# Scan stage: the router runs for two sequences at a time, and X is summed with the expert results on TensorE

## The edit

Three things are done. First, the router of the scan stage works on groups: six pairs of sequences (0 to 11), then the last four singly. For a pair, each small VectorE instruction covers eight tiles instead of four; the normalised rows are written, transposed and turned in two halves of four tiles. A group is begun when its last sequence has been added to X, so the router's code is absent from every other sequence up to the twelfth, and its scatters are spread over the eight states that follow and eight of the next sequence. Second, `gather` sums X itself and the two expert rows in TensorE (three matmuls of 128x512 instead of two), and ScalarE copies the sum to X (`take`, now in its program at n = 1) where VectorE added the sum to X. VectorE's statistics of that sequence begin at n = 2 instead of n = 1. Third, several parts sit at other state numbers.

```diff
-        R = Router(st, k, False, lambda b: psR[:, :], lambda b: psR[:, 0:4 * EXPERTS], lambda b: psR[:, 256:])
+        pairs = [[s, s + 1] for s in range(0, BATCH - 4, 2)] + [[s] for s in range(BATCH - 4, BATCH)]
+        R = Router(st, k, False, None, lambda b: psR[:, 0:2 * ST * EXPERTS], lambda b: psR[:, 256:], [len(one) * ST for one in pairs], ring=True)
+        ended = lambda s: sum(one[-1] <= s for one in pairs)
+        ends = {one[-1]: g for g, one in enumerate(pairs)}
+        END = len(pairs) - 1
...
                     pe.wait_ge(emptied, s * 4 - 2)
-                G.pe(nc, pe, s, s % 2, s // 2, psR)
+                pe.wait_ge(G.arrived[s % 2], s // 2 * 16 + 16)
+                at_least(pe, G.taken, s)
+                nc.tensor.matmul(psR[:, :], k.ident[:, :], four(s), start=True, stop=False)
+                nc.tensor.matmul(psR[:, :], k.ident[:, :], G.store[:, s % 2, :, 0:D], start=False, stop=False)
+                nc.tensor.matmul(psR[:, :], k.ident[:, :], G.store[:, s % 2, :, D:], start=False, stop=True).then_inc(G.summed, 1)
...
                     if dt == 1:
                         pe.wait_ge(G.taken, min(s + 2, BATCH))
                         at_least(pe, added, s - 1)
-                        at_least(pe, R.counted, s - 2)
+                        at_least(pe, R.counted, ended(s - 3))
...
+            def turn_rows(s, g, h):
+
+                if h == 0:
+                    pe.wait_ge(added, s + 1)
+                    pe.wait_ge(mixed, min(s + 3, BATCH) * DT)
+                    at_least(pe, R.rowed, g)
+                else:
+                    pe.wait_ge(R.turned, R.half(g, 0))
+                R.pe_flip_half(nc, pe, g, g % 2, h, psR)
+
+            def logits(g):
+                pe.wait_ge(R.turned, R.half(g, len(pairs[g]) - 1))
+                for h in range(len(pairs[g])):
+                    R.pe_logits_half(nc, pe, g, g % 2, h)
+
+            def places(s, g):
                 pe.wait_ge(added, min(s + 2, LAST))
-                R.pe_2(nc, pe, s, s % 2)
+                R.pe_2(nc, pe, g, g % 2)
...
-                    if n == 4 and older:
-                        places(s - 2)
+                    if n == 5 and placing is not None:
+                        places(s - 2, placing)
...
-                    if n == (10 if after else 8) and before:
-                        logits(s - 1)
+                    if n == (10 if after else 8) and due is not None:
+                        turn_rows(s - 1, due, 0)
                     if n == 10 and after:
                         steps(s + 1, 1)
-                    if n == (11 if after else 9) and before:
-                        R.pe_1b(nc, pe, s - 1, 1 - b)
+                    if n == 11 and due is not None and len(pairs[due]) > 1:
+                        turn_rows(s - 1, due, 1)
+                    if n == (12 if after else 9) and due is not None:
+                        logits(due)
...
+            def take(s):
+                act.wait_ge(G.summed, s + 1)
+                nc.scalar.activation(four(s), psR[:, :], ACT.Copy).then_inc(G.taken, 1)
+
...
+            take(0)
+            take(1)
             N.act_root(nc, act, 0)
...
-                    if n == 1 and older:
-                        R.act_back(nc, act, s - 2)
+                    if n == 1 and later:
+                        take(s + 2)
+                    if n == 1 and placing is not None:
+                        R.act_back(nc, act, placing, range(ST))
+                    if n == 3 and placing is not None and len(pairs[placing]) > 1:
+                        R.act_back(nc, act, placing, range(ST, 2 * ST))
...
-                    if n == (9 if after else 7) and before:
-                        R.act_rows(nc, act, s - 1, 1 - b, (s - 1) // 2)
+                    if n == 8 and later:
+                        normal(s + 2)
+                    if n == (9 if after else 7) and due is not None:
+                        R.act_rows_half(nc, act, due, due % 2, 0)
                     if n == 10 and after:
                         size(s + 1, 0)
-                    if n == (10 if after else 8) and before:
-                        R.act_1(nc, act, s - 1, 1 - b)
+                    if n == (10 if after else 8) and due is not None:
+                        R.act_turn_half(nc, act, due, 0, psR)
                     if n == 10 and after:
                         size(s + 1, 1)
                         soften(s + 1)
+                    if n == 11 and due is not None and len(pairs[due]) > 1:
+                        R.act_rows_half(nc, act, due, due % 2, 1)
+                        R.act_turn_half(nc, act, due, 1, psR)
                     if n == 12 and after:
                         lengthen(s + 1)
-                    if n == (12 if after else 10) and before:
-                        R.act_2(nc, act, s - 1)
...
+                    if n >= 8 and s - 2 in ends:
+                        R.pool_one(pool, ends[s - 2], ends[s - 2] % 2, n - 8)
+                    if n < 8 and s - 3 in ends and len(pairs[ends[s - 3]]) > 1:
+                        R.pool_one(pool, ends[s - 3], ends[s - 3] % 2, n + 8)
...
+            def stats(s):
+                dve.wait_ge(G.taken, s + 1)
+                return N.dve_stats(nc, chain, s)
...
+                before, after, later = there(s - 1), there(s + 1), there(s + 2)
+                due, placing = ends.get(s - 1), ends.get(s - 2)
                 for n in range(NB):
                     state(s, n)
                     if n == 1 and before:
                         gated(s - 1, 1 - b)
-                    if n == 1 and later:
-                        take(s + 2)
-                        small.begin(N.dve_stats(nc, chain, s + 2))
+                    if n == 2 and later:
+                        small.begin(stats(s + 2))
                     if n == 3 and before:
                         add(s - 1)
-                        small.begin(R.norm.dve_stats(nc, chain, s - 1))
-                    if n == 4 and later:
+                    if n == 3 and due is not None:
+                        small.begin(R.norm.dve_stats(nc, chain, due))
+                    if n == 6 and later:
                         small.begin(normalize(s + 2))
-                    if n == 5 and older:
-                        small.begin(R.dve_2c(nc, dve, chain, s - 2, b))
-                    if n == (7 if after else 5) and before:
-                        small.begin(R.dve_0(nc, dve, chain, s - 1, 1 - b, (s - 1) // 2))
-                    if n == (12 if after else 10) and before:
-                        small.begin(R.dve_2a(nc, dve, chain, s - 1, 1 - b))
+                    if n == 6 and placing is not None:
+                        small.begin(R.dve_2c(nc, dve, chain, placing, placing % 2))
+                    if n == (7 if after else 5) and due is not None:
+                        small.begin(R.dve_0(nc, dve, chain, due, due % 2, due // 2))
+                    if n == (13 if after else 10) and due is not None:
+                        small.begin(R.dve_2a(nc, dve, chain, due, due % 2))
                     if n == 13 and after:
                         correct(s + 1)
                     if n == 14 and after:
                         lengthen(s + 1)
-                    if n == (13 if after else 11) and before:
-                        small.begin(R.dve_2b(nc, dve, chain, s - 1, 1 - b))
+                    if n == (14 if after else 11) and due is not None:
+                        small.begin(R.dve_2b(nc, dve, chain, due, due % 2))
```

More of the change, by code:

```diff
@@ L325, in act_turn_half @@
         act.wait_ge(self.flipped, self.half(s, h))
-        nc.scalar.activation(self.xnT[:, h * SEQ:(h + 1) * SEQ], psT[:, 0:SEQ], ACT.Copy).then_inc(self.turned, 1)
+        if self.first:
+            nc.scalar.activation(self.xnT[:, h * SEQ:(h + 1) * SEQ], psT[:, 0:SEQ], ACT.Copy).then_inc(self.turned, 1)
+        else:
+            nc.scalar.activation(self.xnT[:, h * SEQ:(h + 1) * SEQ], psT[:, 0:SEQ], ACT.Identity, scale=self.k.gamma[:, :], bias=self.k.beta[:, :]).then_inc(self.turned, 1)
     def pe_logits_half(self, nc, pe, s, b, h):
@@ L355, in act_rows, with act_back @@
         self.norm.act_apply(nc, act, self.rows(s, b), s).then_inc(self.normed, 1)
-    def act_back(self, nc, act, s):
+    def act_back(self, nc, act, s, tiles=None):
         n = self.norm
         t0, T = self.cut(s)
-        for j in range(T):
+        for j in tiles or range(T):
             x = rows_of(self.k.X, t0 + j)
@@ L1344, in scan_stage @@
         RA, RH, RP = 4, 4, 4
+        ST, NB = SEQ_TILES, STATES
         dA, H, HC = (sb(n, [P, r, DT, SEQ]) for n, r in (("dA", RA), ("H", RH), ("HC", RP)))
-        ST, NB = SEQ_TILES, STATES
         SKIP = 10
@@ L1366, in scan_stage, with four @@
         fronts = [psX[:, 0, :], psX[:, 1, :], ux[:, 0, :], ux[:, 1, :]], [psY[:, 0, :], psY[:, 1, :]]
+        def four(s):
+            return k.X[:, s * ST:(s + 1) * ST, :].rearrange("p a d -> p (a d)")
```

(61 more changed lines are left out.)

## The program it belongs to

```python
x = x + 0.5 * L1_ffn(layernorm(x))         # experts "c": top 2 of 8; their results are added in the scan stage
x = x + L1_attn(layernorm(x))              # the scan, below
x = x + 0.5 * L1_ffn(layernorm(x))         # experts "d": routed in the scan stage

def L1_attn(x):                            # per sequence: 512 tokens, 256 channels, 16 states
    xz = x @ W_in.T;  x, z = halves of xz
    xc = gate[0]*silu(conv1(x)) + gate[1]*silu(conv2(x))
    dt_low, B, C = split(xc @ W_x.T)       # 64, 16, 16
    delta = softplus(dt_low @ W_dt.T + b_dt)
    h[t] = exp(delta[t]*A) * h[t-1] + delta[t]*B[t]*xc[t];  y[t] = sum_n h[t,n]*C[t,n]
    return ((y + D*xc) * silu(z)) @ W_out.T

def L1_ffn(x):                             # routing: softmax of layernorm(x) @ gate_w, top 2, weights
    xn = layernorm(x)*gamma + beta         # the result is sum of the two weighted experts, plus x
```

## Baseline

| | before |
|---|---|
| time, median of 3 runs | 3130.24 us (3128.47 to 3140.60) |
| the profiled execution | time 3140.07 us, span 3138.3 us |
| first and last start of a scan's first half (L1813) | 1633.6 and 2752.4 us, x256 |
| busy in the span | PE 2463.4, DVE 2075.6, ACT 1590.0, POOL 1699.2 us |
| one sequence of the scan stage, 2200.20 to 2272.20 us | DVE 68.92, PE 63.94, POOL 48.05, ACT 44.75 us of 72.00, granted clock 0.93 |
| scans L1813 and L1815 | 1212 and 1195 ns each |
| products L1801 and L1806 | 681 and 691 ns each |

### Its profile

One profiled execution on the slowest core, in us unless ns is written; L12 is line 12 of the kernel. 1 busy time (PEld: TensorE's weight loads), 2 busy tenths in 40 slices (PEclk: granted clock), 3 DMA queues, 4 the chain that ended last, 5 costly groups with the idle time before them and its releaser, 6 DMA issues. The chain is left out here.

```text
span 3138.3 us, 49074 instructions
## 1 busy us (share of the span) xinstructions
PE 2463.4 (78%) x12952; PEld 1741.4 (55%) x12952; DVE 2075.6 (66%) x6083; ACT 1590.0 (51%) x3093; POOL 1699.2 (54%) x1349
## 2 busy tenths in 40 slices
PE   4239996884799744399978888888888889759991
PEld 4239994664699633399933333333343334349991
DVE  6414445775344455155539999999999999955553
ACT  3115554772455443155546666656666666425550
POOL 5745550455355447555515567666666667645551
PEclk9999997996899966699989999999999999979996
DMA  9147771211677532477724344443343344237775
GB/s 329 53 130 228 227 225 58 69 53 41 200 229 227 162 99 76 131 229 225 221 75 141 129 138 142 136 136 127 133 135 123 135 135 141 106 112 228 227 227 171
DMA packets 268819, 479.26 MB, mean 153 GB/s; under 512 B 37453, under 2 KB 181803, under 8 KB 268560
## 3 DMA queue, kind: packets, MB, share of 16 engines
q1 hardware_dynamic: 225280, 405.41, 42.6%
q0 software_dynamic: 34816, 68.00, 6.1%
q10 hardware_dynamic: 8592, 4.33, 0.5%
HBM read 383.22 MB, written 98.54 MB: 154 GB/s over the span
## 5 line engine op out<-in xcount | busy, mean ns | idle before, releaser
L1736 POOL TENSOR_TENSOR ssm_HC<-ssm_H,ssm_BC 128x1024 f32<-128x1024 f32 x255 | 599.8, 2352 | 415.3 <-DVE ssm_psX L1806 343.0
L1492 PE MATMUL ssm_psY<-ssm_HC,ident 128*128 128x512 f32 x1020 | 521.7, 637 | 113.0 <-POOL ssm_HC L1736 113.0
L1650 ACT ACTIVATE ssm_dA<-ssm_delta,A 128x511 f32<-128x511 f32 x512 | 333.0, 710 | 187.9 <-DVE ssm_H L1815 118.7
L1492 PEld LDWEIGHTS ssm_psY<-ssm_HC,ident 128*128 128x128 f32 x1020 | 191.7, 198 | 380.9 <-issue 191.0
L1813 DVE TENSOR_TENSOR_SCAN ssm_H<-ssm_dA,ssm_psX 128x512 f32<-128x512 f32 x256 | 310.2, 1212 | 0.0
L1815 DVE TENSOR_TENSOR_SCAN ssm_H<-ssm_dA,ssm_psX 128x512 f32<-128x512 f32 x256 | 305.8, 1195 | 0.0
L471 POOL DMA_INDIRECT xslots<-att_r_xn,att_r_idx x128 | 128.3, 1002 | 176.9 <-DVE att_r_idx L451 138.7
L877 POOL DMA_INDIRECT b_back<-b_yr,b_to_row x144 | 139.8, 971 | 151.6 <-DVE b_yr L952 129.7
L877 POOL DMA_INDIRECT a_back<-a_yr,a_to_row x144 | 139.8, 971 | 150.7 <-DVE a_yr L952 128.8
L877 POOL DMA_INDIRECT d_back<-d_yr,d_to_row x144 | 139.8, 971 | 147.8 <-DVE d_yr L952 125.8
L877 POOL DMA_INDIRECT c_back<-c_yr,c_to_row x144 | 139.8, 971 | 143.3 <-DVE c_yr L952 119.5
(11 more groups left out here) (566 smaller groups left out, 5814.6 us busy)
## 6 DMA issues: line engine op xcount, KB each, us to landing
ssm_BC<-bc_rows SPq DMA_DIRECT2D x128, 1024.0 KB
a_W<-in_l_pack SPq DMA_DIRECT2D x72, 514.0 KB
b_W<-in_l_pack SPq DMA_DIRECT2D x72, 514.0 KB
c_W<-in_l_pack SPq DMA_DIRECT2D x72, 514.0 KB
d_W<-in_l_pack SPq DMA_DIRECT2D x72, 514.0 KB
a_xs<-xslots SPq DMA_DIRECT2D x72, 131.0 KB
b_xs<-xslots SPq DMA_DIRECT2D x72, 131.0 KB
c_xs<-xslots SPq DMA_DIRECT2D x72, 131.0 KB
```

Of the source, the lines that this page charges most:

```text
L1492: last = nc.tensor.matmul(psY[:, dt, :], k.ident[:, :], HC[:, n % RP, dt, :], start=(n == 0), stop=(n == NB - 1))
L1650: last = nc.scalar.activation(dA[:, n % RA, dt, 1:], delta[:, b, dt, 1:], ACT.Exp, scale=A[:, dt, n:n + 1])
L1736: nc.gpsimd.tensor_tensor(HC[:, n % RP, :, :], H[:, n % RH, :, :], BC[:, n // CHUNK % SLOTS, 1, n % CHUNK:n % CHUNK + 1, :].to_broadcast([ ...
```

## Measured

New time over old: 1.0027, so close to no change.

| | before | after |
|---|---|---|
| time, median | 3138.19 us (3128.00 to 3147.29, 42 runs) | 3145.89 us (3139.42 to 3151.56, 42 runs) |
| ratio to before, 95% interval | 1 | 1.0027 (1.0021 to 1.0033) |
| profiled execution: time, span | 3140.07, 3138.3 us | 3145.66, 3143.6 us |
| busy PE, DVE, ACT, POOL | 2463.4, 2075.6, 1590.0, 1699.2 us | 2480.1, 2050.1, 1595.6, 1684.9 us |
| first and last start of a scan's first half | 1633.6, 2752.4 us | 1637.2, 2758.1 us |

The account below looks back on a forecast made before the run. VectorE was taken to bound the scan stage, busy 68.92 of 72.00 us in a sequence; 28 - 10 + 15 = 33 us saved, less 3 us for new waits, gave 3100 us, 3078 to 3121 us in 8 of 10 cases.

Parts of the forecast that it names:

- VectorE bounds the stage and frees 2 us a sequence: Scan stage: ScalarE takes over VectorE's wait and adding, 28 us over 14 sequences, less 10 us lost waiting at the output's addition.
- Six pairs save about 2.6 us of VectorE's instructions each: Router in the scan stage: six pairs save 36 small instructions each, 3.6 us, less about 1 us for double width: 15 us.
- 3 us off for new waits in the bursts: Scan stage: 3 us deducted because a pair's transposes, turning and places all fall into one sequence.
- The strongest other side: Scan stage: TensorE runs out of slack, VectorE waits 3 us or more each sequence, near 3145 us; no chance of its own.

## Afterwards

### Why the prediction was wrong

The forecast was 3100 us, some 30 us faster than the 3130 us that stood before it; measured was 3146 us against 3138 us, slower by 8 us. The main cause is one wait: VectorE, which bounds the scan stage, stands 6.2 to 7.1 us at the router's logits of each of the six pairs, 40.9 us together, where the forecast had 3 us for such waits. The 38 us more are the size of the whole miss, from 30 us faster to 8 us slower. With VectorE asking for the logits one state later and ScalarE writing the normalised rows of a pair's second four tiles two states earlier, that wait is gone and the kernel takes 3111 us, 0.9923 of the kernel before.

- *VectorE bounds the stage and frees 2 us a sequence when ScalarE takes over adding the gathered sum to X: 28 us, less 10 us of new waits at the addition of the output.* Right in its mechanism. Without the pairs, but with that part and the changed state numbers, the kernel took 3112.23 us, 0.9925 of before, about 24 us less where 18 us were forecast. How the 24 us divide between the two was not measured; an estimate from the runs gives this part about 16 us. The waits at the output's addition were smaller than priced: 5.2 us over the middle of the stage in the changed kernel, and 1.7 us without the pairs.
- *Six pairs save about 2.6 us of VectorE's instructions each, 15 us.* Right as work, wrong as time. Start to start, the router's instructions of two sequences took 8.57 us of VectorE before and 5.88 us after, 2.7 us less. But with the pairs and VectorE still adding the gathered sum the kernel was 24 us slower than before (3159.18 us), and the pairs cost about 32 us when they were added to the kernel of 3112.23 us.
- *3 us off for new waits in the bursts, where a pair's transposes, turning and places fall into one sequence.* This is the step that failed: at the logits alone they were 40.9 us. The burst was priced as work, a few more matmuls on an engine with slack. It should have been followed as a chain with a deadline: ScalarE writes the second four tiles only at n = 11, then TensorE transposes, ScalarE turns, TensorE sums a state with its diagonal and multiplies by the gate's weights, and VectorE asks at the end of n = 13. A group of one sequence has only the first half of that chain, and without pairs there was one wait for logits of 0.4 us from 1750 to 2700 us. In a middle pair VectorE was ready at 2245.57 us and the logits were there at 2252.61 us.
- *The strongest other side: TensorE runs out of slack in every sequence, and the time is near 3145 us.* The time was hit, the mechanism was not, so the hit is luck. TensorE stood idle for 4.33 us in the very stretch, the same work with two parts moved took 3111 us, and four useless matmuls more in each pair made the kernel 13 us faster. The pause itself had a price that the forecast left out: the granted clock fell from 1.00 to 0.50 in it, which made up about 2 of the 7 us. Only in a small measure was this side right: once the wait was gone, TensorE was busy without a pause for 22 us around the burst.

Small terms behind the main one: the stage's first scan starts 3.5 us later (1637.2 against 1633.6 us), because ScalarE now does both first copies before the first norm's square root (1597.80 against 1594.27 us); the first sequence wins most of it back. And where the pairs end, VectorE waits once for 4.20 us until the sixteen scatters of the last pair have left the buffer.

The pairs without the long wait are worth nothing over single groups (3111.19 against 3112.23 us), and the profiles of the two show where the gain goes. With the pairs VectorE is busy for 12.7 us less from the first sequence's gate to the sixteenth's, but idle for 13.8 us more: 9.7 us in small waits in the sequences with the pairs, and 4.1 us behind them, nearly all of it the wait for the scatters. What stays open is the cause of the small waits. The largest in a middle pair, 1.38 us at a scan, stands behind a convolution that TensorE, busy without a pause, reached late; no run took that apart.

### What to carry to other kernels

In a software pipeline woven into a loop, merging two small jobs halves the instructions, but it can lengthen the chain between engines within one period, as it did here. Before pricing the saved instructions, follow the longest chain through the other engines' program order and compare its end with the place where the bounding engine asks. Here the place of one question was worth 21 us and the whole merger nothing. And look at TensorE's pauses ahead of something that is waited for: here a pause of 4.33 us was followed by matmuls at half the clock.

### What was unexpected of the hardware

Adding four matmuls of 128x512 to a pause of TensorE in each of six pairs made the kernel 13 us faster: with them the diagonal matmuls behind the pause took 1.88 us, without them 3.62 us at a granted clock of 0.50. Moving 1.63 us of ScalarE's work forward lengthened another pause of TensorE from 1.65 to 3.19 us. Behind the shorter pause the granted clock had been 1.00; behind the longer one it was 0.50 for 5.6 us.
